# Two seams of a decoder kernel: work of the next stage put into the last heads, GpSimd's first stacks put behind v's split

**Profiler page.** One profiled execution on the slowest core, in us unless ns is written; L12 is line 12 of the kernel. 1 busy time (PEld: TensorE's weight loads), 2 busy tenths in 40 slices (PEclk: granted clock), 3 DMA queues, 4 the chain that ended last, 5 costly groups with the idle time before them and its releaser, 6 DMA issues. The chain is left out here.

```text
span 1826.8 us, 26352 instructions
## 1 busy us (share of the span) xinstructions
PE 1612.8 (88%) x8780; PEld 1136.3 (62%) x8812; DVE 1308.1 (72%) x2362; ACT 937.8 (51%) x1932; POOL 684.0 (37%) x638
## 2 busy tenths in 40 slices
PE   7999978999857899997589989999889979999995
PEld 5788865555425456565466656566657757687774
DVE  6476757666768899995468486684849979876674
ACT  3221216777655556664357456364644545555552
POOL 5034344766512232322222132221322215565563
PEclk9999999999977899998899999999899999999998
DMA  6200018533020000000512112121313100000000
GB/s 207 70 24 1 9 38 227 166 97 111 3 94 1 1 1 1 1 1 0 164 39 70 53 53 70 35 70 53 100 36 118 54 29 1 1 24 1 24 23 24
DMA packets 66848, 95.71 MB, mean 52 GB/s; under 512 B 12176, under 2 KB 28688, under 8 KB 66716
## 3 DMA queue, kind: packets, MB, share of 16 engines
q1 hardware_dynamic: 58460, 80.40, 14.4%
q0 software_dynamic: 6144, 12.60, 2.6%
q10 hardware_dynamic: 2112, 1.05, 0.2%
HBM read 56.25 MB, written 4.19 MB: 33 GB/s over the span
## 5 line engine op out<-in xcount | busy, mean ns | idle before, releaser
L2659 PE MATMUL bank<-fp_xT,fp_weights_values 128*128 128x512 f32 x704 | 185.2, 402 | 14.4 <-DVE fp_gate L2559 11.6
L1520 ACT ACTIVATE causal_probs<-bank,causal_neg 128x512 f32<-128x512 f32 (+3 forms) x256 | 134.3, 531 | 114.2 <-DVE causal_neg L1612 74.3
L2659 PEld LDWEIGHTS bank<-fp_xT,fp_weights_values 128*128 128x128 f32 x704 | 129.6, 189 | 58.1 <-DVE fp_gate L2559 19.0
L2684 PE MATMUL bank<-fp_wd,fp_hT 128*128 128x512 f32 x528 | 133.2, 393 | 4.7 <-DVE X L2581 3.5
L1410 POOL DMA_DIRECT2D causal_qS<-causal_qk x96 | 48.2, 508 | 228.2 <-DVE causal_qk L1570 227.8
L2568 DVE SCALAR_TENSOR_TENSOR fp_up<-bank,fp_weights_scales,fp_up 128x512 f32<-128x512 f32 x132 | 99.1, 751 | 44.0 <-ACT fp_up L2465 36.5
L779 ACT ACTIVATE heads_probs<-bank,heads_neg 128x512 f32<-128x512 f32 x128 | 88.2, 690 | 79.0 <-DVE heads_neg L815 79.0
L815 DVE TENSOR_REDUCE heads_neg<-bank 128x1 f32<-128x512 f32 x128 | 86.8, 680 | 56.5 <-PE bank L860 56.3
L964 POOL TENSOR_TENSOR ternary_z<-ternary_z 128x1024 f32<-128x1024 f32 x16 | 37.7, 2354 | 217.6 <-DVE ternary_z L1111 217.6
L2684 PEld LDWEIGHTS bank<-fp_wd,fp_hT 128*128 128x128 f32 x528 | 98.5, 188 | 28.5 <-issue 6.7
L1207 PE MATMUL bank<-weights_raw,ternary_qT 128*128 128x512 bf16 x433 | 105.8, 390 | 7.9 <-ACT weights_raw L618 5.7
(11 more groups left out here) (256 smaller groups left out, 4150.1 us busy)
## 6 DMA issues: line engine op xcount, KB each, us to landing
pairs_xd<-X SPq DMA_DIRECT2D x64, 128.0 KB, 2.7
pairs_cd<-in_ctx SPq DMA_DIRECT2D x64, 128.0 KB, 2.8
causal_qS<-causal_qk SPq DMA_DIRECT2D x96, 64.0 KB, 2.8
causal_qS<-causal_qk POOLq DMA_DIRECT2D x96, 64.0 KB, 2.5
causal_kS<-causal_qk SPq DMA_DIRECT2D x96, 64.0 KB, 2.6
causal_kS<-causal_qk POOLq DMA_DIRECT2D x96, 64.0 KB, 2.5
X<-in_x SPq DMA_DIRECT2D x4, 1024.0 KB, 7.7
heads_cT<-in_ctxT SPq DMA_DIRECT2D x4, 1024.0 KB, 6.1
```

The costliest lines, as they stand in the source:

```text
L1520: act.activation(probs_of(i)[:, h + one], view[:, one], ACT.Exp, bias=neg[:, G % 2, at:at + 1], accum_out=total[:, G % 2, at:at + 1]).then ...
L2659: last = pe.matmul(banks[4 + g][:], values[:, g, n % NI, of], xT[:, part, g], start=part == 0, stop=part == 1)
L2684: last = pe.matmul(banks[t][:], hT[:, n % SLOTS, a, t * P:(t + 1) * P], wd[:, c, i], start=i == 0 and k == 0, stop=i == NI - 1 and k == 2)
```

**Starting point.**

| what | value |
| --- | --- |
| median of three runs (lowest, highest) | 1826.65 us (1825.36, 1827.33) |
| the profiled execution: time, span | 1828.94 us, 1826.8 us |
| busy over the span: TensorE, VectorE, ScalarE, GpSimd | 1612.8, 1308.1, 937.8, 684.0 us |
| TensorE busy in 236 to 240, 240 to 244, 244 to 248, 248 to 252 | 4.00, 2.81, 1.92, 0.00 us |
| granted TensorE clock in 248 to 250, 250 to 256, 256 to 258, 258 to 260 | 1.00, 0.50, 0.79, 1.00 |
| twelve score matmuls from 253.36 | 4.63 us |
| GpSimd's stack of pair 0, of pair 1 | 233.08 to 241.95, 242.04 to 250.84 |
| first score matmul of the heads | 270.78 |
| GpSimd's stack of pair 2 ends; its first score matmul | 295.46; 297.22 |
| TensorE busy in 500 to 510, 510 to 515, 515 to 525, 540 to 550 | 6.99, 0.00, 3.70, 4.68 us |
| granted clock in 510 to 515, 515 to 520, 520 to 525, 525 to 530 | 0.78, 0.50, 0.69, 1.00 |
| VectorE busy in 560 to 600, of 40 us | 36.55 us |

**Task.**

```python
# 1. rotary attention over x, four heads' worth of features in one softmax
q = (x @ q_w.T + q_b) * scale;  kv = x @ kv_w.T + kv_b
attn = softmax(rope(q) @ rope(k).T);  x = layernorm(x + (attn @ v) @ o_w.T)
# 2. eight heads over the feature axis: x as queries, ctx as keys and values
sm = softmax(qh.T @ kh * scale);  x = layernorm(x + gamma * (sm applied to ctx))
# 3. ternary feed-forward block
def act_quant(x):    s = 128 / clip(max|x|, 1e-5);    return clip(round(x * s), -128, 127) / s
def weight_quant(w): s = 1 / clip(mean|w|, 1e-5);     return clip(round(w * s), -1, 1) / s
gate = act_quant(x) @ weight_quant(w_gate).T;  up = act_quant(x) @ weight_quant(w_up).T
z = silu(gate) * up
x = layernorm(x + act_quant(fwht(z)) @ weight_quant(w_down).T)
```

**Change tried.** In the rotary attention GpSimd waits for the last v split before it stacks pairs 0 and 1. In the heads, the multiplication of the identity by gamma moves from VectorE's start to its ninth tile. After the last heads' tiles VectorE quantises ternary tile 0 and rounds chunk 4, TensorE transposes the quantised tile, and ScalarE keeps it and chunk 4; the norm's last statistics, root and two scales move from the heads' end into the ternary stage's first steps. TensorE waits for each chunk of gate and of up by itself. The buffers for this lie where the pairs' first buffers were. Lines that only move names or buffers are left out.

```diff
--- before.py
+++ after.py
@@ -341,6 +341,8 @@
                     if b and o == 5:
                         norm.root(pool, b - 1)
                 low(b, NQ - 1)
+
+            pool.wait_ge(v_low, B * NT)
             pairs.stack(pool, 0)
             pairs.stack(pool, 1)
 
@@ -665,7 +667,7 @@
         pool.wait_ge(self.stacked, g + 1)
 
 
-def head_attention(nc, block, names, past, pairs, ctxT_in, gamma_in, w_ternary, weights, X, norm_tiles, banks, ident):
+def head_attention(nc, block, names, past, pairs, start, ctxT_in, gamma_in, w_ternary, weights, X, norm_tiles, banks, ident):
 
 
     DH, NH = 64, 2
@@ -738,6 +740,8 @@
                     sp.dma_start(cT[:, b % 2], rows(ctxT_in[b])).then_inc(cT_loaded[b % 2], 16)
                 if FIRST_LOAD <= g < FIRST_LOAD + 8:
                     weights.load(sp, g - FIRST_LOAD, w_ternary)
+            sp.wait_ge(pairs.stacked, PAIRS)
+            start.load_hadamard(sp)
             for n in (8, 9):
                 sp.wait_ge(weights.kept, n - 5)
                 weights.load(sp, n, w_ternary)
@@ -765,7 +769,6 @@
                 add(g)
                 if g >= 1:
                     norm.root(pool, 0, g - 1)
-            norm.root(pool, 0, PAIRS - 1)
 
         @block.scalar
         def _(act):
@@ -795,19 +798,21 @@
                     weights.sum(act, g - FIRST_SUM, (3, 5).index(k))
                 if (g, k) in KEEP_AT:
                     weights.keep(act, KEEP_AT.index((g, k)))
+            start.keep_q(act, 0)
+            weights.keep(act, 4)
 
         @block.vector
         def _(dve):
             past.over(dve)
             norm.constants(dve)
-            dve.wait_ge(gamma_loaded, 16)
-            dve.tensor_scalar(gamma_eye[:], ident, gamma[:, 0:1], None, ALU.mult).then_inc(gamma_ready, 1)
-            for n in range((PAIRS - 1) * TILES + 29):
+            for n in range((PAIRS + 1) * TILES + 2):
                 g, k = divmod(n, TILES)
                 if (g, k) in PAST_STATISTICS_AT:
                     past.norm.statistics(dve, B - 1, PAST_STATISTICS_AT.index((g, k)))
                 if (g, k) == (1, 1):
                     past.norm.variance(dve, B - 1)
+                    dve.wait_ge(gamma_loaded, 16)
+                    dve.tensor_scalar(gamma_eye[:], ident, gamma[:, 0:1], None, ALU.mult).then_inc(gamma_ready, 1)
                 if (g, k) in PAST_SCALE_AT:
                     past.norm.scale(dve, B - 1, (PAST_SCALE_AT.index((g, k)),))
                 if n < ALL:
@@ -833,10 +838,14 @@
                     if j >= 2:
                         dve.wait_ge(norm.summed, j - 1)
                     dve.tensor_tensor(part[:, j % 2], banks[5 + j % 2][:], spread[:, j % 2], ALU.mult).then_inc(scaled, 1)
-                if k == 3 and 2 <= g <= PAIRS + 1:
+                if k == 3 and 2 <= g <= PAIRS:
                     norm.statistics(dve, 0, g - 2)
-                if k == 4 and 3 <= g <= PAIRS + 2:
+                if k == 4 and 3 <= g <= PAIRS:
                     norm.scale(dve, 0, g - 3)
+                if (g, k) == (PAIRS, 7):
+                    start.quantized(dve, 0)
+                    weights.shift(dve, 4)
+                    weights.clip(dve, 4)
                 if g == MEANS - 1 and k == 6:
                     weights.total(dve, slice(0, 2), 1)
                 if g == MEANS and k == 5:
@@ -903,11 +912,80 @@
                                 one = inverse[:, j % 2, hh * NF + qq:hh * NF + qq + 1].to_broadcast([P, DH])
                                 last = pe.matmul(banks[7][at, qq * P:(qq + 1) * P], one, gamma_eye[:], start=True, stop=True)
                         last.then_inc(spread_ready, 1)
+            start.turn_q(pe, 0)
 
         return Past(norm, names, m.sems)
 
 
-def ternary_ffn(nc, block, names, past, w_ternary, weights, hadamard, X, norm_tiles, banks, ident):
+class TernaryStart:
+
+
+
+    EPS = 1e-5
+    QB = 128.0
+
+    def __init__(self, nc, names, weights, hadamard, X, banks, ident):
+        m = self.m = Memory(nc, None, names, "ternary_start")
...
+
+    def load_hadamard(self, sp):
+        sp.dma_start(self.had[:], self.hadamard).then_inc(self.had_loaded, 16)
+
+    def quantized(self, dve, t):
+        i = slice(t % NT, t % NT + 1)
+        x = self.X[:, t // NT, t % NT, :]
+        if t == 0:
+            dve.tensor_copy(self.eye16[:], self.ident).then_inc(self.eye_ready, 1)
+        dve.tensor_reduce(self.peak[:, i], x, AX, ALU.max, apply_absolute_value=True).then_inc(self.peaked, 1)
+        dve.wait_ge(self.peaked, t + 1)
+        dve.tensor_scalar(self.step_x[:, i], self.peak[:, i], self.EPS, None, ALU.max).then_inc(self.stepped, 1)
+        dve.wait_ge(self.stepped, t + 1)
+        dve.reciprocal(self.peak[:, i], self.step_x[:, i]).then_inc(self.inverted, 1)
+        dve.tensor_scalar(self.steps[:, t % NT], self.weights.mean[:, 0:2], self.step_x[:, i], 1 / self.QB, ALU.mult, ALU.mult)
+        dve.wait_ge(self.inverted, t + 1)
+        dve.tensor_scalar(self.rate[:, i], self.peak[:, i], self.QB, None, ALU.mult).then_inc(self.rated, 1)
+        dve.wait_ge(self.rated, t + 1)
+        dve.tensor_scalar(self.q32[:], x, self.rate[:, i], ROUND, ALU.mult, ALU.add).then_inc(self.q_shifted, 1)
+        dve.wait_ge(self.q_shifted, t + 1)
+        if t >= 2:
+            dve.wait_ge(self.q_turned, t - 1)
+
+        dve.tensor_scalar(self.q[:, t % 2], self.q32[:], ROUND + self.QB - 1, ROUND, ALU.min,
+                          ALU.subtract).then_inc(self.q_ready, 1)
+
+    def turn_q(self, pe, t, bank=None):
+        pe.wait_ge(self.eye_ready, 1)
+        pe.wait_ge(self.q_ready, t + 1)
+        to = (self.banks[5][:] if bank is None else bank).bitcast(BF16)
+        for k in range(NF):
+            last = pe.transpose(to[:, k * P:(k + 1) * P], self.q[:, t % 2, k * P:(k + 1) * P], self.eye16[:])
+        last.then_inc(self.q_turned, 1)
+
+    def keep_q(self, act, t, bank=None):
+        act.wait_ge(self.q_turned, t + 1)
+        source = (self.banks[5][:] if bank is None else bank).bitcast(BF16)
+        act.activation(self.qT[:, t % 2].rearrange("p f n -> p (f n)"), source[:, 0:D], ACT.Copy).then_inc(self.qT_ready, 1)
...
-                if t == 3:
+                if t == 0:
+                    past.norm.root(pool, 0, TILES - 1)
+                if t == 4:
                     past.clear(pool, norm.var_ready)
...
-                if t == 0:
+                if t == 0 and c:
                     weights.keep(act, 4 + c)
...
-                if tile(t + 1):
+                if tile(t + 1) and t >= 0:
                     n = t + 1
-                    act.wait_ge(q_turned, n + 1)
                     if n >= 2:
                         act.wait_ge(up_ready, CH * (n - 1))
-                    act.activation(qT[:, n % 2].rearrange("p f n -> p (f n)"), bank("qT", n, 0)[:].bitcast(BF16)[:, 0:D],
-                                   ACT.Copy).then_inc(qT_ready, 1)
+                    start.keep_q(act, n, bank("qT", n, 0)[:])
                 if t in (2, 3):
                     for n in (2 * t + 4, 2 * t + 5):
...
-            dve.tensor_copy(eye16[:], ident).then_inc(eye_ready, 1)
...
+                if tile(t):
+                    start.quantized(dve, t)
...
-                if t:
+                if t > 0:
                     quantized(t + 1)
                 butterfly_stage(t - 1, 2)
                 if t == -1:
-                    for n in (4, 5, 6):
+                    for n in (5, 6):
                         round_weights(n)
+                    past.norm.statistics(dve, 0, TILES - 1)
+                if t in (0, 1):
+                    past.norm.scale(dve, 0, TILES - 2 + t)
+                if t == 2:
+                    dve.wait_ge(past.norm.normed, TILES)
                 if t == 2:
                     weights.means(dve, slice(2, 3), banks[4][:, 0:1], 2)
...
-                if t == 0:
-                    pe.wait_ge(weights.kept, 5 + c)
                 for to, w, ready, freed in ((banks[c % 2], gate, gate_ready, silu_ready), (banks[2 + c % 2], up, up_ready, z_ready)):
                     if n >= 2:
                         pe.wait_ge(freed, n - 1)
+                    if t == 0:
+                        pe.wait_ge(weights.kept, (CH if w is up else 0) + c + 1)
                     for k in range(NF):
...
-                if tile(t + 1):
-                    n = t + 1
-                    pe.wait_ge(q_ready, n + 1)
-                    to = take("qT", n, 0).bitcast(BF16)
-                    for k in range(NF):
-                        last = pe.transpose(to[:, k * P:(k + 1) * P], q[:, n % 2, k * P:(k + 1) * P], eye16[:])
-                    last.then_inc(q_turned, 1)
+                if tile(t + 1) and t >= 0:
+                    start.turn_q(pe, t + 1, take("qT", t + 1, 0))
...
```

More of the change, by code:

```diff
@@ L905, in _, with place, room @@
                         last.then_inc(spread_ready, 1)
+            start.turn_q(pe, 0)
         return Past(norm, names, m.sems)
```

(42 more changed lines are left out.)

**Outcome.** New time over old: 0.985, so faster.

The changed kernel takes 1798.85 us (median of 4 runs, 1798.15 to 1800.76) against 1826.6 us, a ratio of 0.985 with a 95% interval of 0.9833 to 0.9867. That is 27.8 us off, where 22.3 were forecast. Measured again in another series it took 1800.21 us (4 runs, 1798.0 to 1802.44) against 1826.47 us, ratio 0.9852 (0.9831 to 0.9873), 26.3 us off.

A forecast was written before the change was run, and what follows sets the result against it. The prediction saw TensorE sitting idle at two seams, with VectorE the busiest engine at the ternary start. Its terms, 10 + 1.8 + 10.5 = 22.3 us off 1826.65, gave likeliest 1804.5 us, range 1799 to 1812.

The forecast's parts named there:

- First seam: End of the first attention: with the stacks later, TensorE's idle time and half-clock score matmuls go, together 10 us.
- Gamma at the heads' start: Start of the heads: VectorE's 2.52 us gamma wait and 0.29 us identity; counted 1.8 us, the third pair's stack slack.
- Ternary start: Start of the ternary stage: matmuls 9.5 us sooner, first tile gated 11.7 us sooner; counted 10.5 us after moved work.
- its charge: Ternary stage: VectorE, the busiest engine there, takes over one statistics and two scales, 2.2 us, set against the earlier start.
- The strongest case against: Moved stacks collide with the heads' start, ternary stage gains nothing and pays moved work: 1832 us; slower given 0.02.

**Why the prediction was right in direction and too small.**

The prediction was 1804.5 us with a range of 1799 to 1812; the kernel took 1798.85 us, just below the range (1800.21 in the repeat). The sign, and where the time would come from, held. The sum of 22.3 us was short by 5.5. The largest part of that, 4.2 us (2.8 in the repeat), is the term for the ternary stage's early start; 2.0 lie in code that was not changed.

The 27.8 us have two main causes: the ternary stage's early start, 13.3 to 14.7 us between the heads' last sum and the stage's last output sum, and GpSimd's stacking put behind VectorE's v split, 10.0 us.

**First seam, predicted 10 us, measured 10.0.** The step: GpSimd's stacking of the first two pairs slows VectorE's v split, TensorE idles behind it and then runs at half clock. With nothing changed but the wait in front of the stacks the kernel took 1818.51 us against 1829.19, and the heads started 27.8 us after the first v bias instead of 37.8. The 8 us that two stacks cost VectorE (17.8 against 9.8 us to the first maximum) go. On TensorE, where they are paid, that is its idle time of 6.7 us and the 1.2 us wait for v's bank, and on top 1.6 us of half-clock matmuls (4.63 to 3.01 us for twelve). The prediction put the last at 2 us, from some 2.7 us for twelve matmuls before the gap; in the kernel before those took 3.02 us (from 242.90). With one stack left beside the split the chain took 13.8 us, half way between. The stacks, moved behind the split, ended 1.8 us before the heads began, so nothing was paid back; without the v split beside them the two took 16.5 us, not the 18 that were predicted.

**Gamma at the heads' start, predicted 1.8 us, measured 1.1 to 3.3.** The step: VectorE's 2.5 us wait for gamma and the 0.3 us instruction go, less what the third pair's stack takes back. The fourth tile's scores start 2.60 us after the first instead of 5.42, a gain of 2.8. At the third pair TensorE then waits 1.51 us for GpSimd's stack, and 1.2 us are left there (25.02 against 26.21 us from the heads' start). Over the whole heads it is 1.1 us in the changed kernel, 1.6 in its repeat, 3.3 between the kernel with only the wait and gamma moved and the one with the wait alone. The mechanism is shown; its size isn't resolved, since the last pair's output matmuls, part of them at half clock, alone differ by up to 1.4 us between these traces (5.12 to 6.55 us).

**Ternary start, predicted 10.5 us, measured 13.3 to 14.7: the term that failed.** The prediction had the first matmul 9.5 us sooner and the first tile's last gating (VectorE's product of gate and up) 11.7 us sooner, and charged about half of the 2.2 us of statistics and scales that move into the stage. The first matmul came 9.7 us sooner (0.28 us after the last sum instead of 9.94). Tile 0's last gating came 14.0 us after the last sum instead of 26.5, 12.5 us sooner, and tile 1's copy 12.3 us sooner (13.78 against 26.08). So the forecast of 14.8 us from last sum to last gating, with no moved work in it, was too long: it took 14.0 us with the moved statistics and one scale inside.

Where the 12.5 us come from is read from the two traces. In the kernel before VectorE was held 2.6 us by the norm's tail and its wait for GpSimd's root, took 2.3 us to quantise tile 0 and 2.5 us to round chunk 4, and waited three times, 6.6 us in all, for TensorE; TensorE in turn waited 9.9 us, in four waits, for ScalarE to keep up's chunks one by one. In the changed kernel all of this is gone, VectorE goes through the first tile almost without a gap (13.5 of 14.0 us busy), and the moved statistics cost it 1.1 us; a moved scale takes 0.6 us where VectorE would else wait for TensorE (0.7 us with the norm's tail put back). Two of these are confirmed by runs. With chunk 4 rounded in the stage again the copy came 16.25 us after the last sum, 2.5 us later. With the norm's tail put back at the heads' end, and all else kept, it came 15.29 us after it, 1.5 us later: the move saves 2.6 us and costs 1.1. The prediction had the cost nearly right and named no term for the saving, so its charge was wrong in sign. Tile 0's early quantising and TensorE's separate waits for gate and up were not run by themselves; their share is read from the traces only. That VectorE was the busiest engine in the stage is an average: in the kernel before it was busy 2.0 of the 10 us from 530 to 540.

A further 1.0 to 2.4 us came between tile 1's copy and the stage's last down. From tile 1's to tile 6's copy it is 101.3 to 102.1 us in the four kernels with all or most of the early start and 102.9 to 103.0 in the four without, so this part comes with the change; what gives it stays open. The granted clock alone doesn't explain it: it was 0.90 in the changed kernel, 0.87 in its repeat and 0.85 before, but with the norm's tail put back the stretch took 101.6 us at 0.85.

**Not in the sum: 2.0 us behind the ternary stage.** No instruction there was changed. From the last down to the end the profiles have 959.4 us before, 957.4 in the changed kernel and 956.4 in its repeat, but 959.0 to 961.0 in the other five kernels, two of which have nearly the whole change. The half-clock stretches fall at other places from kernel to kernel: one at about 1205 to 1215 us in the kernel before has none answering to it in the changed one, and the lead of the changed kernel at the same instructions grows there by 2.7 us (23.7 to 26.4), after it had shrunk from 26.1 at the last down to 22.1 near 1043. So this part is a difference that was measured but not one that the change is shown to cause.

The strongest case against, that the moved stacks would end too late and the ternary stage would give its early start back, did not occur on either count.

**What to carry to other kernels.**

Before putting work for the next stage on an idle engine, look at what the neighbour's instructions take beside it: a wait that starts GpSimd 9.4 us later gained 10 us. Moved work is not priced by an engine's busy share over a stage but by the place it leaves and the place it lands: the statistics cost their length, 1.1 us, in a queue without a gap, but at the hand-over between stages the same tail had held VectorE 2.6 us, its wait for GpSimd included. At a hand-over ask for each engine what its first useful instruction waits for, and let that alone be ready before the common wait ends.

**What the runs showed of the hardware.**

Not every VectorE instruction is slowed by GpSimd. Timeline of the kernel before, VectorE against GpSimd's stack of pair 0:

```profile
234.10 1.07 POOL L657 TENSOR_SCALAR pairs_xd<-pairs_xd 128x1024 f32<-128x1024 f32 x1
234.62 1.09 DVE L464 TENSOR_TENSOR rope_v<-rope_qk,rope_v 128x512 fp32r<-128x512 f32 x1 [0.70 <-ACT rope_v L391]
235.26 1.37 POOL L659 TENSOR_SCALAR pairs_xS<-pairs_xd 128x1024 fp32r<-128x1024 f32 x1
235.63 1.27 DVE L158 TENSOR_SCALAR X<-X,norm_mean_var,norm_rstd 128x512 f32<-128x512 f32 x1
236.59 2.57 POOL L661 TENSOR_TENSOR pairs_cL<-pairs_cd,pairs_cH 128x1024 fp32r<-128x1024 f32 x1
236.83 0.67 DVE L462 TENSOR_TENSOR rope_qk<-bank,rope_fold_bias 128x512 f32<-128x512 f32 x1
```

The split L464 and the scale L158 work from SBUF to SBUF. Each ends 0.3 to 0.6 us after the GpSimd instruction that was running when it started (235.71 after 235.17, 236.90 after 236.63), whatever its own length: 0.69 and 0.54 us without GpSimd. The bias L462 reads one operand from PSUM and keeps its 0.67 us beside a GpSimd instruction of 2.57 us; so do the score maxima in the changed kernel, 0.69 us beside a stack. The Trainium skill, page "SBUF — State Buffer", section "Who interferes with whom", states that a VectorE instruction with two SBUF inputs contends with a GpSimd instruction that reads SBUF, that a tensor_scalar in one of its two-port modes contends too, that one with at most one SBUF input outside those modes does not, and that the one that comes second blocks until the other is done. This case's trace agrees, with 1.51 against 0.69 us for the split, 2.61 against 0.54 us for the scale and 0.67 us for the bias.

The second surprise was TensorE's clock behind a short gap. With one stack beside the split TensorE idled 2.69 us, after four microseconds in which it had been busy for 1.75. Windows of that kernel (stretch, its length, busy time and instructions of PE, PEld, DVE, ACT, POOL, granted clock, DMA share, GB/s):

```profile
244.00:248.00 4.00, 1.75 (x8) 1.13 (x6) 3.30 (x7) 1.02 (x2) 1.33 (x2) 1.00 0.00 0
248.00:250.00 2.00, 1.55 (x9) 1.35 (x10) 0.78 (x2) 2.00 (x7) 1.92 (x3) 0.95 0.00 0
250.00:253.40 3.40, 3.40 (x11) 2.56 (x10) 0.00 (x0) 0.22 (x1) 3.26 (x3) 0.53 0.00 0
```

The clock fell to 1.2 GHz after TensorE had already resumed (0.95 granted from 248 to 250, 0.53 in the 3.4 us behind), and was back at 1.00 from 253.4 to 258. Cutting the idle time from 6.68 to 2.69 us saved almost none of that loss (4.57 against 4.63 us for twelve matmuls). With both stacks behind the split TensorE was busy 3.87 of the 4 us from 244 to 248, and the twelve took 3.01 us.
